# Rounding engine per lookup job, low part per chunk, early activation tables, and new lookup placement in an adaLN transformer block

### Which function is being tuned?

```python
mod = (silu(c) @ wmod).reshape(2, 6, 1, 512)          # sa, ca, ga, sb, cb, gb
h = layernorm(x) * (1 + ca) + sa                      # x: (2, 2048, 512)
q, k, v = heads(h @ q_w.T + q_b), heads(h @ k_w.T + k_b), heads(h @ v_w.T + v_b)
qp, kp = elu(q) + 1, elu(k) + 1                       # linear attention, 16 heads
kv = einsum('bhsd,bhse->bhde', kp, v)
attn = einsum('bhsd,bhde->bhse', qp, kv) / (einsum('bhsd,bhd->bhs', qp, kp.sum(2)) + eps)
x = x + ga * (attn @ o_w.T + o_b)
h = layernorm(x) * (1 + cb) + sb
gate, up = h @ lut[gate_idx].T, h @ lut[up_idx].T     # lut: 16 values; idx: (1376, 512)
x = x + gb * ((silu(gate) * up) @ lut[down_idx].T)
```

### What was edited?

Five things change. The rounding of a lookup job's high part is done by ScalarE or VectorE as `HIGH_ON_ACT` says (nine jobs on ScalarE, eight on VectorE). The low part of a transposed chunk of rows goes by TensorE and ScalarE or, for three of twelve chunks, by VectorE alone, as `REST_ON_PE` says; a second semaphore counts VectorE's. ScalarE runs a one-column Exp right after its first Silu, and a one-column Silu after the last tile. All lookup step lists have new values.

```diff
--- before.py
+++ after.py
@@ -70,14 +70,18 @@
 
 STEPS = 5 * len(JOBS) + 1
 MADE = LEAVES + 1
-DVE_PRE = [2, 5, 5, 6, 8, 10, 13, 13, 14]
-DVE_TILE = [15, 15, 15, 20, 21, 22, 25, 27, 27, 30, 31, 33, 33, 34, 34, 35, 35, 38, 38, 41, 41, 42, 42, 44, 44, 47, 47, 50, 52, 52, 52, 52]
-DVE_CHAIN = [53, 53, 53, 54, 55, 56, 56, 56]
-DVE_FFN = [58, 62, 62, 62, 62, 64, 67, 70, 70, 70, 70, 74, 75, 75, 79, 82, 82, 83, 83, 84, 86, 86]
-ACT_PRE = [8, 8, 18, 18, 24, 26, 27]
-ACT_TILE = [29, 32, 33, 36, 37, 44, 47, 51, 54, 57, 59, 60, 64, 64, 67, 67, 68, 71, 72, 75, 77, 80, 80, 81, 85, 87, 91, 91, 94, 96, 96, 99]
-ACT_CHAIN = [99, 99, 103, 103]
-ACT_FFN = [106, 106, 109, 110, 116, 116, 121, 121, 121, 127, 127, 131, 135, 139, 139, 139, 147, 150, 150, 150, 154, 154]
+
+
+HIGH_ON_ACT = [1, 1, 1, 1, 0, 1, 0, 0, 0, 0, 1, 1, 1, 0, 0, 1, 0]
+REST_ON_PE = [1, 1, 1, 0, 1, 1, 1, 1, 1, 0, 0, 1]
+DVE_PRE = [0, 3, 3, 5, 9, 11, 13, 13, 15]
+DVE_TILE = [15, 17, 17, 19, 21, 22, 24, 28, 29, 30, 30, 30, 30, 33, 33, 34, 34, 36, 36, 39, 41, 41, 41, 43, 43, 47, 51, 51, 51, 51, 51, 51]
+DVE_CHAIN = [51, 52, 52, 53, 54, 54, 54, 55]
+DVE_FFN = [59, 59, 62, 63, 64, 64, 64, 67, 68, 71, 71, 75, 75, 75, 81, 82, 82, 82, 82, 83, 85, 86]
+ACT_PRE = [4, 8, 18, 20, 26, 26, 27]
+ACT_TILE = [30, 33, 35, 36, 37, 43, 48, 52, 54, 54, 57, 59, 61, 61, 65, 65, 66, 69, 70, 72, 75, 75, 79, 81, 81, 82, 91, 91, 91, 94, 94, 94]
+ACT_CHAIN = [98, 98, 103, 103]
+ACT_FFN = [105, 110, 111, 111, 119, 119, 120, 120, 122, 122, 126, 126, 136, 140, 140, 144, 144, 148, 148, 151, 154, 154]
 
 
 USES = "CA_R CA_C MAXK SA_R SA_C MAXV BK_R BK_W MAXQ BV_R BV_W GA_R GA_W BQ_R BQ_C CB_R CB_C SB_R SB_C MAXH GB_R GB_W".split()
 ...
@@ -238,6 +242,16 @@
 
         def c1(i):
             return sc[:, i:i + 1]
+
+        def rests(n):
+
+            return sum(REST_ON_PE[:max(0, n - KC)])
+
+        def rows_ready(eng, n):
+
+            if rests(n):
+                eng.wait_ge(h_done, rests(n))
+            eng.wait_ge(h_dve_done, n - rests(n))
 
         def rows_of(j):
             return P if j < FC - 1 else TAIL
@@ -416,6 +430,7 @@
         def _(act):
             act.wait_ge(c_in, 16)
             act.activation(silu_c[:], ct[:], ACT.Silu).then_inc(silu_done, 1)
+            act.activation(c1(C_WARM), ct[:, 0:1], ACT.Exp)
 
             def sum_abs(w):
 
@@ -432,7 +447,7 @@
 
             def h_rest(g, c):
 
-                act.wait_ge(rest_done, KC * (g - 1) + c + 1)
+                act.wait_ge(rest_done, rests(KC * g + c + 1))
                 act.activation(h[g % 2][:, 1, c], xT_bank(g, c)[:], ACT.Copy).then_inc(h_done, 1)
 
             def k_acts(T):
@@ -477,7 +492,7 @@
                 for i in range(first, end):
                     u, k = divmod(i, MADE)
                     if k == HALF or u == len(JOBS):
-                        if u:
+                        if u and HIGH_ON_ACT[u - 1]:
                             high_part(u - 1)
                         continue
                     k -= k > HALF
@@ -538,13 +553,15 @@
                     for c in turned(g, t, 0):
                         h_hi(g + 1, c)
                     for c in rested(g, t, 0):
-                        h_rest(g + 1, c)
+                        if REST_ON_PE[KC * g + c]:
+                            h_rest(g + 1, c)
                     leaves_to(ACT_TILE[2 * T])
                     v_copy(T)
                     for c in turned(g, t, 1):
                         h_hi(g + 1, c)
                     for c in rested(g, t, 1):
-                        h_rest(g + 1, c)
+                        if REST_ON_PE[KC * g + c]:
+                            h_rest(g + 1, c)
                     if T in (2, 3):
                         for k in (2 * T - 4, 2 * T - 3):
                             split_high(W_Q, k)
@@ -552,6 +569,7 @@
                         q_acts(t)
                     leaves_to(ACT_TILE[2 * T + 1])
 
+            act.activation(c1(C_WARM), ct[:, 0:1], ACT.Silu)
             leaves_to(ACT_CHAIN[0])
             act.wait_ge(attT_done, 1)
             act.activation(att_T.rearrange("p k n -> p (k n)"), bank[0][:], ACT.Copy).then_inc(attT_read, 1)
@@ -626,7 +644,7 @@
 
             def h_lo(g, c):
                 dve.wait_ge(h_hi_done, KC * g + c + 1)
-                dve.tensor_tensor(h[g % 2][:, 1, c], xT_bank(g, c)[:], h[g % 2][:, 0, c], ALU.subtract).then_inc(h_done, 1)
+                dve.tensor_tensor(h[g % 2][:, 1, c], xT_bank(g, c)[:], h[g % 2][:, 0, c], ALU.subtract).then_inc(h_dve_done, 1)
 
             def largest(use):
 
@@ -697,11 +715,17 @@
                     space_for(u)
                     dve.wait_ge(picked, PICKS * u + 4)
                     take(u, 3, top, leaf[0:r, 5:6], 1)
+                    if not HIGH_ON_ACT[u]:
+                        dve.wait_ge(picked, PICKS * (u + 1))
+                        dve.tensor_copy(job_halves(u)[0], value_of(u)).then_inc(high_done, 1)
+
+            def value_of(u):
+                r, w, n = job_shape(u)
+                return leaf[0:r, first_leaf(u), 0:w * n].rearrange("p (w n) -> p w n", w=w)
 
             def low_part(u):
-                r, w, n = job_shape(u)
                 hi, lo = job_halves(u)
-                value = leaf[0:r, first_leaf(u), 0:w * n].rearrange("p (w n) -> p w n", w=w)
+                value = value_of(u)
                 dve.wait_ge(high_done, u + 1)
                 dve.tensor_tensor(lo, value, hi, ALU.subtract).then_inc(low_done, 1)
 
@@ -883,6 +907,9 @@
                     kp_tile(T)
                     if g == OWN and t:
                         qp_sum(t - 1)
+                    for c in rested(g, t, 0):
+                        if not REST_ON_PE[KC * g + c]:
+                            h_lo(g + 1, c)
                     look_to(DVE_TILE[2 * T])
                     small_use(use_of(T))
                     if T in (2, 3):
@@ -890,6 +917,9 @@
                             split_low(W_Q, k)
                     if t in (1, 2) and g + 2 < GROUPS:
                         stat_rows(g + 2, range(2 * t - 2, 2 * t))
+                    for c in rested(g, t, 1):
+                        if not REST_ON_PE[KC * g + c]:
+                            h_lo(g + 1, c)
                     look_to(DVE_TILE[2 * T + 1])
 
             dve.wait_ge(kv_done, ALL_TILES)
@@ -1031,7 +1061,7 @@
                     pe.wait_ge(xn_done, TILES * (g + 1))
                 if g:
 
-                    pe.wait_ge(h_done, KC * g + max(c - 1, 0))
+                    rows_ready(pe, KC * g + max(c - 1, 0))
                 for t in range(TILES):
                     last = pe.matmul(xT_bank(g, c)[:, t * P:(t + 1) * P], xh[:, t, c * P:(c + 1) * P], ident[:], is_transpose=True,
                                      start=(t == 0), stop=(t == TILES - 1), skip_group_check=True)
@@ -1046,7 +1076,7 @@
                 g, t = divmod(T, TILES)
                 for k in range(KC):
                     if t == 0 and w == W_K:
-                        pe.wait_ge(h_done, KC * g + k + 1)
+                        rows_ready(pe, KC * g + k + 1)
                     if T == 0:
                         pe.wait_ge(w_done, KC * w + k + 1)
                     cut = [h[g % 2][:, i, k, t * P:(t + 1) * P] for i in range(2)]
@@ -1113,7 +1143,8 @@
                         key(T)
                     key_bias(T)
                     for c in rested(g, t, 0):
-                        rest(g + 1, c)
+                        if REST_ON_PE[KC * g + c]:
+                            rest(g + 1, c)
                     for c in turned(g, t, 0):
                         xT(g + 1, c)
                     small_use(use_of(T))
```

More of the change, by code:

```diff
@@ L110 @@
 (C_TMP, C_BOUND, C_AMAX, C_POW, C_INV, C_MXO, C_INV_K, C_INV_V, C_INV_Q, C_NEG_K, C_NEG_Q, C_POS_K, C_POW_L, C_INV_L, C_POW_H,
- C_INV_H, C_INV_G, C_HID, C_INV_D, C_SPLIT, C_T0, C_T1, C_SUM) = range(23)
+ C_INV_H, C_INV_G, C_HID, C_INV_D, C_SPLIT, C_T0, C_T1, C_WARM, C_SUM) = range(24)
 SC_COLS = C_SUM + 3
@@ L214, in adaln_kernel @@
         table_ready, masked, leaves_made, picked, high_done, low_done = sems("table_ready masked leaves_made picked high_done low_done")
-        stats_raw, stats_done, nmr_done, xn_done, xT_done, h_hi_done, rest_done, h_done = sems(
-            "stats_raw stats_done nmr_done xn_done xT_done h_hi_done rest_done h_done")
+        stats_raw, stats_done, nmr_done, xn_done, xT_done, h_hi_done, rest_done, h_done, h_dve_done = sems(
+            "stats_raw stats_done nmr_done xn_done xT_done h_hi_done rest_done h_done h_dve_done")
         k_psum, v_psum, k_neg, k_exp, kp_done, v_done, kv_done = sems("k_psum v_psum k_neg k_exp kp_done v_done kv_done")
```

### What does the profiler show before the change?

The page is one execution under the profiler, slowest core; times in us unless marked ns, Lnnn a source line. Parts: engine busy times, 40 slices in busy tenths (PEclk is TensorE's granted clock), DMA queues, the critical chain, the costliest instruction groups (busy, mean ns, idle before and its releaser), DMA issues.

```text
span 330.6 us, 4382 instructions; the slowest of 8 cores (328.3 to 330.6 us)
## 1 busy us (share of the span) xinstructions
PE 262.4 (79%) x1636; PEld 120.6 (36%) x1636; DVE 268.4 (81%) x363; ACT 255.2 (77%) x300; POOL 75.2 (23%) x86
## 2 busy tenths in 40 slices
PE   0404759319952999999999994989499999999994
PEld 0202513115410454454544442334244444444451
DVE  2399989959999999719989986688599997999725
ACT  5798968569999999989999996700399959896620
POOL 4044000270077000960000000006301212150423
PEclk9999878758985899999999999699879999999999
DMA  5999970004000000082000000000000000000003
GB/s 149 329 252 323 324 229 1 0 2 141 2 0 1 2 0 2 3 241 95 16 2 14 0 19 0 0 2 6 0 0 1 2 0 0 3 0 0 2 0 127
DMA packets 11269, 18.92 MB, mean 57 GB/s; under 512 B 1040, under 2 KB 3184, under 8 KB 11248
## 3 DMA queue, kind: packets, MB, share of 16 engines
q1 hardware_dynamic: 11248, 18.64, 18.5%
HBM read 17.59 MB, written 1.05 MB: 56 GB/s over the span
## 4 chain that ended last, share of the span: by engine, by line
PE 59%; DVE 18%; ACT 9%; DMA 6%; issue 3%; POOL 3%; SPq 1%; DVEq 0%; ACTq 0%; POOLq 0%
PE bank L972 16%; PE bank L973 15%; PE bank L974 15%; DVE leaves L670 7%; DMA index_ring<-in_gu 6%; ACT leaves L492 5%; PE bank L1163 3%; PE bank L985 2%; DVE w_split L653 2%; PE bank L1150 2%; DVE stats L622 1%; PE bank L1078 1%; PE bank L1036 1%; ACT w_split L459 1%; DVE ffn_words L706 1%
## 5 line engine op out<-in xcount | busy, mean ns | idle before, releaser
L492 ACT ACTIVATE leaves<-bit_masks,lut_s,lut_step 128x1024 f32<-128x1024 uint8 (+2 forms) x136 | 153.9, 1194 | 3.8 <-DVE bit_masks L664 3.0
L670 DVE COPY_PREDICATED leaves<-bit_masks,leaves 128x2048 f32<-128x2048 uint8 (+2 forms) x68 | 126.0, 1852 | 5.1 <-ACT leaves L492 3.7
L972 PE MATMUL bank<-w_split,h_all 128*128 128x512 f16 x128 | 50.9, 397 | 5.8 <-ACT h_all L436 3.4
L973 PE MATMUL bank<-w_split,h_all 128*128 128x512 f16 x128 | 50.8, 397 | 0.0
L974 PE MATMUL bank<-w_split,h_all 128*128 128x512 f16 x128 | 50.6, 395 | 0.0
L972 PE MATMUL bank<-h_all,ffn_words 128*128 128x512 f16 (+1 forms) x88 | 34.6, 393 | 1.9 <-DVE h_all L946 1.9
L973 PE MATMUL bank<-h_all,ffn_words 128*128 128x512 f16 (+1 forms) x88 | 34.4, 391 | 0.0
L974 PE MATMUL bank<-h_all,ffn_words 128*128 128x512 f16 (+1 forms) x88 | 34.4, 390 | 0.0
L409 POOL TENSOR_TENSOR w_split<-w_split 128x512 f16<-128x512 f32 (+1 forms) x11 | 18.6, 1698 | 67.3 <-ACT w_split L576 67.3
L376 POOL TENSOR_SCALAR ve<-mv 128x4 f32<-128x4 f32 x4 | 9.1, 2277 | 96.5 <-DVE mv L625 96.5
L473 ACT ACTIVATE ffn_words<-leaves 128x1024 f16<-128x1024 f32 (+2 forms) x17 | 17.3, 1016 | 12.4 <-DVE leaves L670 12.4
(11 more groups left out here) (154 smaller groups left out, 443.0 us busy)
## 6 DMA issues: line engine op xcount, KB each, us to landing
ffn_words<-in_wmod SPq DMA_DIRECT2D x6, 1024.0 KB, 13.4
xg<-in_x SPq DMA_DIRECT2D x4, 1024.0 KB, 14.1
index_ring<-in_gu SPq DMA_DIRECT2D x10, 128.0 KB, 8.6
ffn_words<-in_kwT SPq DMA_DIRECT2D x1, 1024.0 KB, 13.0
ffn_words<-in_vwT SPq DMA_DIRECT2D x1, 1024.0 KB, 17.7
ffn_words<-in_qwT SPq DMA_DIRECT2D x1, 1024.0 KB, 15.0
xg<-in_owT SPq DMA_DIRECT2D x1, 1024.0 KB, 10.5
out<-xg SPq DMA_DIRECT2D x4, 256.0 KB, 2.1
```

Of the source, the lines that this page charges most:

```text
L492: act.activation(leaf[0:r, leaf_slot(u, k), 0:w * n], mask[0:r, u % 2, 0, 0:w * n], ACT.Identity, scale=lut_step[0:r, k:k + 1], bias=lut_s ...
L670: dve.copy_predicated(out[:, :, 0:w * n], on.to_broadcast([r, kept, w * n]), data[:, :, 0:w * n]).then_inc(picked, 1)
L972: pe.matmul(dst, a_hi, b_hi, start=start, stop=False, skip_group_check=True)
L973: pe.matmul(dst, a_hi, b_lo, start=False, stop=False, skip_group_check=True)
```

### How fast was the old version?

| | before |
|---|---|
| time, median of 3 runs | 332.24 us (330.76 to 332.71) |
| profiled execution: its own time | 332.42 us |
| profiled execution: span of the slowest core | 330.6 us (all cores 328.3 to 330.6) |
| busy share of the span | PE 79%, DVE 81%, ACT 77%, POOL 23% |
| chain that ended last, by engine | PE 59%, DVE 18%, ACT 9%, DMA 6%, issue 3%, POOL 3% |
| L492 ACT, one leaf, mean of all shapes | 1194 ns x136 |

### What happened to the run time?

New time over old: 1.0053, so slower.

| | before | after |
|---|---|---|
| time, median of 10 runs each | 332.11 us | 333.82 us |
| ratio after to before, 95% interval | | 1.0053 (1.0039 to 1.0067) |
| profiled execution: its own time | 332.42 us | 334.07 us |
| profiled execution: span of the slowest core | 330.6 us | 332.3 us |
| busy DVE, ACT, POOL | 268.4, 255.2, 75.2 us | 279.1, 247.6, 82.9 us |

A forecast was written before the change was run, and what follows sets the result against it. Bounds: VectorE to about 61 us, VectorE and ScalarE alternating to 105, TensorE from 110 to 205 and in the feed-forward part. Placement 2.6 us plus TensorE 0.6 gave 3.2: 332.2 becomes 329.0 us, range 324.5 to 333.0.

The forecast's parts named there:

- VectorE and ScalarE alternate on the chain: From about 61 to 105 us, these two engines were taken to bound the kernel in turn.
- move forward into VectorE's idle time near 70 us: Lookup steps 15 and 16 go earlier on VectorE, part of the 2.6 us placement gain, with no cost counted.
- The placement's other gain: Ahead of the fourth tile's key and value bias, fewer lookup operations on VectorE and ScalarE: 2.6 us gained.
- a last selection (1.39 us): On VectorE ahead of the fourth tile's value bias, 24 lookup steps instead of 25: 1.39 us removed.
- one table leaf (1.19 us): On ScalarE ahead of the fourth tile's key, one lookup operation leaves the path: 1.19 us.
- The three matmuls: Three of twelve high-part subtractions leave TensorE in its full stretch, 0.21 us each: 0.6 us gained.
- rounding on VectorE gives nothing: Rounding moved to VectorE lands where that engine has idle time: no gain.
- The table loads: Two 1.28 us loads leave ScalarE's path, one while TensorE waited for normalised rows, one under full TensorE: no gain.
- The strongest way to the other side: One more selection step before the key weights' low parts could lose 3.9 us, ending at 333 to 336 us.

### Why was the prediction wrong?

Forecast were 329.0 us and a change of minus 1.0%; measured were 333.8 us against 332.1, plus 0.53% (ratio 1.0053, 1.0039 to 1.0067), outside the range of 324.5 to 333.0 us.

**The main cause.** The change moves two lookup steps of VectorE, 15 and 16 (masks and two selections, 4.8 us), to a point near 70 us, while GpSimd is writing the normalised rows of the second group, for which TensorE waits. With the selections beside them GpSimd's four writes take 6.56 us instead of 3.04, and TensorE's transposes start at 76.5 us instead of 73.1 (medians of eight cores). With this one move taken back and all the rest of the change kept, the writes take 3.03 us, the transposes start at 73.0 us, and the kernel takes 0.9905 (0.9883 to 0.9926) of the time before. With this one move alone made in the kernel before, the writes take 6.4 us and it takes 1.0073 (1.0058 to 1.0089). So it is the meeting with VectorE's work and not the place in GpSimd's program; that the selections weigh most in it, and the masks little, is read from single writes (0.77 us alone, 1.02 to 1.04 beside masks, 1.76 to 3.03 beside selections) and was not tried by itself. The pair cost more than the whole loss, as the rest of the change gained: at the last addition the changed kernel is 2.2 us behind (medians), of which 1.2 stand at the fourth addition after attention and 1.0 come from a second, smaller meeting of the same kind, told below.

**The step that failed** is the sentence that steps 15 and 16 "move forward into VectorE's idle time near 70 us", which put the cost of the move at nothing. The idle time was there (2.36 us of waiting for an exponential on ScalarE). But the prediction had VectorE and ScalarE alternate on the chain from 61 to 105 us, while from the second group's statistics to its transposes the engine that bounded the stretch was GpSimd, 9.3 us from its first operation to the start of the transposes, and its writes are slowed by VectorE's selections: 3.5 us here. This could have been read from the trace of before, where GpSimd's four writes for the second group, beside an idle VectorE, took 3.04 us, and the same four for the third group, beside a low part and three selections, 8.09:

```profile
97.60 8.09 POOL L389 TENSOR_SCALAR xh<-xg,rstd,nmr 128x512 f32<-128x512 f32 x4 [0.22 <-POOL nmr L379]
```

The Trainium skill, page SBUF — State Buffer, section Who interferes with whom, says that the two engines share a pair of SBUF ports as an exclusive lock, that a VectorE instruction with two SBUF inputs contends with a GpSimd instruction that reads SBUF, and that the order of issue decides which one is blocked. By that rule a selection, which reads a mask and data, contends with GpSimd's writes, which read rows. The trace agrees that they contend, with 3.5 us more for writes beside 4.1 us of selections. It does not show the order: the write that took 3.03 us is recorded as starting 0.08 us ahead of the selection beside it. VectorE can lose too: a mask operation that takes 0.29 us elsewhere took 0.70 us there.

**The placement's other gain, forecast as 2.6 us, was there in size** and was hidden by this. It was to be a last selection (1.39 us) gone from VectorE's way to the fourth tile's value bias, and one table leaf (1.19 us) gone from ScalarE's way ahead of that tile's key. From the second group's statistics to the value bias the medians give 43.6 us before, 44.7 us after, and 40.5 us after with the two steps taken back: 3.1 us less than before. On one core each (spans of 330.6 and 327.6 us), 43.26 became 40.49 us: 0.78 us between the statistics and the transposes, where a small GpSimd operation took 0.20 us instead of 1.19 because the selection that had run beside it came earlier; 0.90 us from there to the fourth tile's key product, where the leaf had been counted; and 1.09 us from there to the bias, where the selection of 1.39 us was counted and was indeed gone (1.53 us to the next start), against 0.60 us for the low part of a chunk that the change puts there. That the sum comes near 2.6 is in part luck: the 0.78 us stood nowhere in the forecast, and neither did the 0.60. So it is with the whole: with the two steps taken back the kernel gained 0.95%, some 3.2 us, just the forecast sum, out of partly other terms.

**The three matmuls were to give 0.6 us in the full stretch; only two of them stood there.** Before, TensorE ran the twelve subtractions at 75, 79, 84 and 88 us, and at 115 us and later. The first of the three that are gone is that of 88 us, ahead of the value bias; its replacement is the low part of 0.60 us on VectorE's way to that bias, so there the exchange cost time. The other two are 0.4 us. From the value bias to the fourth addition 126.17 us became 125.60 (medians), which fits, but nothing was changed that would show these two alone.

**That rounding on VectorE gives nothing was wrong in both directions.** With all of it, and the chunks' low parts, put back on the engines of before, the changed kernel took 1.0110 of the time before, 0.6% more than with them moved, since TensorE then waits 0.8 to 1.6 us for ScalarE in its full stretch. Rounding alone, without the low parts, was not tried. With the old lists kept, and only the engines and the two one-column activations changed, it took 1.0102. There the low part of a chunk and the rounding of a job, 0.6 us each, stand ahead of the value bias, and TensorE waits up to 2.3 us for another low part on VectorE. So the same choice of engines gains 0.6% under one order and, together with the two activations, costs 1.0% under the other; the delays named here are only a part of that 1.0%.

**The table loads, forecast to give nothing, did not show**: the Exp load of 1.28 us moved from 61.93 us to 2.61 us, and around its old place TensorE waited for GpSimd's rows in either kernel (11.7 and 14.4 us); the Silu load moved from 243.01 to 206.20 us. They were not tried alone. The Trainium skill, page ScalarE: Activation LUTs, section What ACT_TABLE_LOAD costs, gives about 1283 ns for the load and about 1380 ns for a drain. The trace agrees on the 1.28 us. It shows no drain, and here the measurement decides: the load began 0.02 us after the operation before it ended and the exponential 0.01 us after the load.

**The strongest way to the other side was the wrong one.** The risk named was a selection step set ahead of the key weights' low parts, 3.9 us. The low parts did come at 40.1 instead of 35.3 us, but VectorE made that up before the second group's statistics, which start 0.66 us later (medians). With the order of the steps ahead of the tiles put back the ratio was 1.0040 (1.0024 to 1.0056), not told apart from 1.0053.

**At the end**, a last selection placed behind the fourth tile's second statistics met GpSimd again: 1.15 us instead of 0.19 for one small operation on the chain, on all eight cores. This is the 1.0 us lost behind the fourth addition. Moved away, it gave 1.0 us there and lost it in the feed-forward part, where TensorE then waited 1.4 us instead of 0.2 for a low part: ratio 1.0057 (1.0043 to 1.0071).

### What carries over to other kernels?

An idle gap of one engine is only free if no other engine that bounds that stretch is slowed by what is put there: look up how long the bounding engine's operations take beside the work in question, elsewhere in the same trace, before the work is moved. Where the order on several engines is fixed by lists, the choice of engine and the order are one change: here, each time with the two early activations, the new engines under the old lists cost 1.0%, the new lists with the old engines 1.1%, both together 0.5%, and both without one misplaced pair of steps gained 0.95%.

### What did the runs show of the hardware?

- GpSimd's normalising write of 128x512 f32 took 0.77 us beside an idle VectorE. In the second group it took 1.02 to 1.04 us beside mask operations and 1.76 to 3.03 us beside one or two predicated copies. Four in a row took 3.04 us alone and 5.95 to 8.09 us beside two or three such copies. Its one-column operations of 0.19 us took 1.15 us when a 1.30 us predicated copy ran beside them.
- TensorE came back from the wait for the second group at the lower of its two clock levels (granted 0.50 of 2.4 GHz), and how long it stayed there differed from core to core and from run to run: before, 3.3 to 6.2 us behind the start of the transposes (median of eight cores 4.7), after, 4.4 to 6.2 us (median 5.5). The slowest core before reached full clock at 76.4 us, 3.3 us after its restart at 73.1; the slowest core after at 83.3 us, 6.2 us after its restart at 77.05. As TensorE works at half speed there (a matmul of 512 columns every 0.43 us instead of 0.22), this alone is an estimated (6.2 - 3.3) / 2, about 1.5 us, between these two cores, of the same size as effects looked for here. At the head of the feed-forward part it went the other way: both reached full clock near 243.6 us, though the one after had started 2.8 us later.
- A rounding copy of 128x1024 from f32 to f16 took 0.61 us to the next start on VectorE and 0.95 us on ScalarE.
